# Banded local attention on eight cores: probability blocks placed by SP-queue transfers in place of ScalarE and VectorE copies

### Which function is being tuned?

```python
def local_attention(q, k, v):          # b, h, n, d; w = 32
    bq = q.reshape(b, h, nw, w, d)
    bk2, bv2 = look(bk), look(bv)      # each window with the window before it: 64 keys
    sim = einsum('bhwie,bhwje->bhwij', bq, bk2) * 8.0
    sim = where(mask, -max, sim)       # keys after the query, or over 32 before it
    attn = softmax(sim, -1)
    return einsum('bhwij,bhwje->bhwie', attn, bv2)

for i in range(6):
    x = attn_layer(shift_tokens(x), ...) + x     # l2-normed, rotated q and k, as above
    x = ffn_layer(shift_tokens(x), ...) + x      # layer norm, a * gelu(gate)
```

### What does the change do?

All copies into `band` and `band_past` are removed from ScalarE and VectorE. A new function of the SP queue, `place_blocks`, makes the same blocks with one transfer each, up to nine a unit; a transfer of a full block moves 32 partitions x 8 pieces of 128 B. The two counters of placed blocks become one that counts transfers. The order of the SP queue's other work is rearranged around it.

```diff
+            def place_blocks(w):
+                m = w // GROUPS
+                sp.wait_ge(transposed, w + 1)
+                need(sp, valued, w)
+                for q in range(min(WPT, WINS[m])):
+                    rows, nj = slice(WIN * q, WIN * (q + 1)), with_window(m, q)
+                    own, past = probs_t[rows, 0:nj, :, 1, :], probs_t[rows, 0:nj, :, 0, :]
+                    sp.dma_start(band[rows, 0:nj, :, WIN * q:WIN * (q + 1)], own).then_inc(placed, 16)
+                    if q:
+                        sp.dma_start(band[WIN * (q - 1):WIN * q, 0:nj, :, WIN * q:WIN * (q + 1)], past).then_inc(placed, 16)
+                if TL[m] > 1:
+                    sp.dma_start(band[P - WIN:P, 0, :, P:SPAN], probs_t[0:WIN, 1, :, 0, :]).then_inc(placed, 16)
+                if has_past(m):
+                    q = WIN * past_block(m)
+                    sp.dma_start(band_past[q:q + WIN, PAST_BLOCKS.index(past_block(m)), :, :], probs_t[0:WIN, 0, :, 0, :])\
+                        .then_inc(placed, 16)
...
             def body(n, u, unit, step):        # the SP queue
 
+                unit(place_blocks, u - 2)
                 unit(keep_past_keys, u + 1)
+                unit(keep_past_keys, u)
+                unit(keep_past_keys, u + 2)
+                unit(place_blocks, u - 1)
+                unit(load_parts, u + 1)
+                unit(load_parts, u + 2)
                 unit(load_parts, u + 3)
-                unit(keep_past_keys, u)
                 unit(keep_past_keys, u + 3)
+                unit(place_blocks, u)
                 step(next_rotary, n)
-                unit(load_parts, u + 5)
-                unit(load_parts, u + 6)
-                unit(keep_past_keys, u + 6)
-
+                unit(place_blocks, u + 1)
...
             def heads(w):
-                pe.wait_ge(placed, 2 * (w + 1))
-                pe.wait_ge(placed_too, w + 1)
+                pe.wait_ge(placed, 16 * blocks_placed(w))
...
-            def place_own(w):                  # ScalarE; place_past(w) goes too
...
             def transpose_probs(w):
-                need(dve, placed, 2 * w)
-                need(dve, placed_too, w)
+                need(dve, placed, 16 * blocks_placed(w - 1))
...
-            def place_own(w):                  # VectorE
```

More of the change, by code:

```diff
@@ L53 @@
 FIRST_MASK, NEXT_MASK = range(2)
-PLACED_TOO = 1
 KEYS_TOO = 2
@@ L146, in past_copies, with block_copies, blocks_placed @@
     return sum(has_past(m) for m in range(n + 1))
+def block_copies(m):
+    wins = min(WPT, WINS[m])
+    return wins + (wins - 1) + (TL[m] > 1) + has_past(m)
+def blocks_placed(w):
+    return sum(block_copies(x // GROUPS) for x in range(w + 1))
 def need(eng, sem, count):
@@ L266, in macaron @@
         rows_summed, sums_inverted, normed = sem("rows_summed"), sem("sums_inverted"), sem("normed")
-        transposed, placed, placed_too = sem("transposed"), sem("placed"), sem("placed_too")
+        transposed, placed = sem("transposed"), sem("placed")
         valued, o_saved, v_proj, v_saved = sem("valued"), sem("o_saved"), sem("v_proj"), sem("v_saved")
@@ L394, in body @@
             def body(n, u, unit, step):
+                unit(place_blocks, u - 2)
                 unit(keep_past_keys, u + 1)
+                unit(keep_past_keys, u)
[3 more added lines that the diff above has]
+                unit(load_parts, u + 2)
                 unit(load_parts, u + 3)
-                unit(keep_past_keys, u)
                 unit(keep_past_keys, u + 3)
+                unit(place_blocks, u)
                 step(next_rotary, n)
-                unit(load_parts, u + 5)
-                unit(load_parts, u + 6)
-                unit(keep_past_keys, u + 6)
+                unit(place_blocks, u + 1)
+            sp.wait_ge(cleared, CLEARED)
             emit(body, 0)
@@ L811, in some_values @@
                 run(V[0:m, n % 3, j, V_HALF * half:V_HALF * (half + 1)], pV[0:m, :], ACT.Copy).then_inc(v_saved, 1)
-            def place_own(w):
[L815 to L837, removed]
             def place_keys(w):
@@ L927, in body @@
                 unit(guess_lengths, u)
-                unit(place_own, u - 2)
                 unit(some_values, u, 1)
-                unit(place_past, u - 2)
                 unit(square_keys, u + 1)
@@ L938, in body @@
                 unit(some_values, u + 1, 0)
-                unit(place_own, u - 1)
-                unit(place_past, u - 1)
                 unit(exponentials, u)
@@ L947, in body @@
                 unit(guess_lengths, u + 2)
-                unit(place_own, u)
-                unit(place_past, u)
                 step(keep_centred, n - 1)
@@ L962, in body @@
                 step(gates, n - 1)
-                unit(place_own, u + 1)
                 step(next_input, n + 1)
-                unit(place_past, u + 1)
                 unit(exponentials, u + 2)
```

### What did one profiled run look like?

The page is one execution under the profiler, slowest core; times in us unless marked ns, Lnnn a source line. Parts: engine busy times, 40 slices in busy tenths (PEclk is TensorE's granted clock), DMA queues, the critical chain, the costliest instruction groups (busy, mean ns, idle before and its releaser), DMA issues.

```text
span 1063.4 us, 30572 instructions; the slowest of 8 cores (1055.1 to 1063.4 us)
## 1 busy us (share of the span) xinstructions
PE 944.9 (89%) x11104; PEld 715.8 (67%) x11104; DVE 824.3 (78%) x2053; ACT 843.1 (79%) x1936; POOL 487.3 (46%) x463
## 2 busy tenths in 40 slices
PE   2889999999999999999867679999999999999995
PEld 1667767777777677777654457777777777777674
DVE  2798888888888889888724487787877987878782
ACT  2488898989888989889842368888888889888874
POOL 5454636545545555554500154444544544544330
PEclk9999999999999999999988789999989999999896
DMA  7310130040031022022200040050130220410100
GB/s 245 94 29 3 34 89 2 2 118 5 3 98 24 2 61 62 2 61 62 81 1 1 0 116 7 2 121 2 42 81 2 62 62 2 103 20 2 17 7 8
DMA packets 65475, 46.10 MB, mean 43 GB/s; under 512 B 52016, under 2 KB 53808, under 8 KB 65072
## 3 DMA queue, kind: packets, MB, share of 16 engines
q1 hardware_dynamic: 65328, 44.15, 16.8%
HBM read 37.67 MB, written 0.18 MB: 36 GB/s over the span
## 4 chain that ended last, share of the span: by engine, by line
PE 63%; ACT 12%; issue 11%; DVE 10%; DMA 1%; POOL 1%; SPq 1%; DVEq 0%; ACTq 0%; POOLq 0%
PE psum L559 13%; PE psum L597 6%; PE psum L423 6%; PE psum L584 5%; PE psum L433 5%; PE psum L483 4%; PE psum L639 4%; PE psum L486 4%; PE psum L484 3%; ACT squares L854 3%; PE psum L666 2%; ACT band L835 2%; PE psum L517 2%; DVE q_terms L1115 2%; PE psum L519 1%
## 5 line engine op out<-in xcount | busy, mean ns | idle before, releaser
L1351 POOL TENSOR_TENSOR probs<-probs,inv_sum 128x512 f32<-128x512 f32 (+1 forms) x96 | 89.8, 935 | 332.0 <-DVE inv_sum L1076 332.0
L559 PE MATMUL psum<-khat,q_rotated 128*32 128x256 f32 x2608 | 168.5, 389 | 11.7 <-issue 11.7
L483 PE MATMUL psum<-xs,wqk_split 128*128 128x256 f32 (+2 forms) x384 | 124.0, 323 | 28.4 <-ACT xs L784 21.5
L1359 POOL TENSOR_TENSOR k_rotated<-k_terms 128x512 f32<-128x512 f32 (+2 forms) x96 | 107.1, 1116 | 77.7 <-DVE k_terms L1115 77.7
L1366 POOL TENSOR_TENSOR q_rotated<-q_terms 128x512 f32<-128x512 f32 (+2 forms) x96 | 106.9, 1114 | 70.0 <-DVE q_terms L1115 69.7
L559 PEld LDWEIGHTS psum<-khat,q_rotated 128*32 128x32 f32 x2608 | 82.5, 111 | 70.6 <-issue 29.9
L1115 DVE SCALAR_TENSOR_TENSOR k_terms<-psum,vecs,rotary 128x512 f32<-128x512 f32 (+2 forms) x192 | 118.0, 656 | 4.1 <-ACT squares L854 3.9
L1344 POOL TENSOR_TENSOR probs<-probs,inv_q 128x512 f32<-128x512 f32 (+1 forms) x96 | 89.8, 936 | 64.7 <-DVE probs L1106 64.0
L486 PE MATMUL psum<-xs,wqk_split 128*128 128x256 f32 (+2 forms) x384 | 113.2, 295 | 5.7 <-DVE xs L1037 5.7
L1115 DVE SCALAR_TENSOR_TENSOR q_terms<-psum,vecs,rotary 128x512 f32<-128x512 f32 (+2 forms) x192 | 117.9, 655 | 0.0
L820 ACT ACTIVATE band<-probs_t 32x256 f32<-32x256 f32 (+1 forms) x288 | 109.3, 380 | 9.1 <-DVE probs_t L1085 4.9
(11 more groups left out here) (136 smaller groups left out, 2050.9 us busy)
## 6 DMA issues: line engine op xcount, KB each, us to landing
wqk<-w_qk_dram SPq DMA_DIRECT2D x48, 256.0 KB, 6.0
wv<-w_v_dram SPq DMA_DIRECT2D x12, 512.0 KB, 6.3
wo<-w_o_dram SPq DMA_DIRECT2D x12, 512.0 KB, 5.1
khat<-khat SPq DMA_DIRECT2D x48, 128.0 KB, 3.6
rotary<-rot_dram SPq DMA_DIRECT2D x2, 2048.0 KB, 12.6
w<-w_dram SPq DMA_DIRECT2D x12, 341.0 KB, 5.9
w<-w_dram SPq DMA_DIRECT2D x12, 192.0 KB, 6.7
V<-mask_dram SPq DMA_DIRECT2D x1, 768.0 KB, 5.8
```

The costliest lines, as they stand in the source:

```text
L483: mm(out, high, xs[:, 0, 0:TOK[n]], start=True, stop=False)
L559: last = mm(bank[WIN * q:WIN * (q + 1), j * width:(j + 1) * width], qr[:, ab, WIN * i:WIN * (i + 1)], khat[:, gw, ab, :, WIN * i:WIN * (i ...
```

### What were the times without the change?

| what | value |
|---|---|
| time, median of 3 runs | 1065.62 us (1063.9 to 1065.92) |
| profiled execution, its own time | 1065.19 us |
| span of the slowest core in the profile | 1063.4 us |
| TensorE busy | 944.9 us, 89% |
| ScalarE (ACT) busy | 843.1 us, 79% |
| VectorE (DVE) busy | 824.3 us, 78% |
| GpSimd (POOL) busy | 487.3 us, 46% |
| chain that ended last | PE 63%, ACT 12%, issue 11%, DVE 10% |
| DMA packets | 65475, of which 52016 under 512 B |

### What was expected?

TensorE was taken to bound mid-step, a chain through ScalarE and VectorE the step boundary. 1065.6 - 48 + 42 + 55 gave about 1115 us, lowered to 1108 because some delays fall into existing waits; range 1030 to 1185.

### What happened to the run time?

New time over old: 1.1955, so slower.

1274.63 us (1266.79 to 1281.86) against 1065.68 us: ratio 1.1955, 95% interval 1.1923 to 1.1987, some 209 us slower. The direction was forecast, the size was not: 1274.63 us lies far above the range of 1030 to 1185 us.

The account below looks back on a forecast made before the run.

Parts of the forecast that it names:

- The latency of a unit's blocks: From a unit's transpose to its band matmuls: eight blocks on the SP queue take about 5 us, which about fits.
- Past keys and weights behind one another in the queue: SP queue: past keys late behind blocks in odd steps, 42 us; blocks late behind weights in even steps, 55 us.
- The gain from a freed ScalarE: ScalarE around the step boundary: without the copies, 2 us a step gained over 24 steps, 48 us.
- the prediction's best case: SP queue: weights and blocks don't delay each other, past keys arrive in time, 1025 us; faster overall got 0.30.

### Why was the prediction right in direction and far too low?

The main cause of the 209 us is the number of transfers on one queue. Each of the new transfers holds the SP queue for about 0.6 us, at 16 as at 32 KB, a unit needs eight or nine (792 in 96 units), and the blocks reach TensorE about 8 us after the transpose. The queue's order is the second cause. The prediction took its loss from the order alone. With only the order mended the kernel took 1.1136 times the time before, still some 121 us more. So the direction came out right for the smaller of two reasons, which is partly luck.

**The latency of a unit's blocks: the step that failed.** The prediction put eight blocks at about 5 us after the transpose, 3.2 us of it from their 128 B pieces at the rate of a keys transfer, and concluded that this "about fits". The issue, not the pieces, sets the series. In the trace after, the 16 KB transfers (L396) and the larger ones (L392, mostly 32 KB) have the same median issue, 0.595 us (count: min/median/max ns, first and last start in us):

```profile
L392 SPq DMA_DIRECT2D band<-probs_t x384: 585/595/2110, 47.1 to 1247.2; - x192
...
L396 SPq DMA_DIRECT2D band<-probs_t x72: 585/595/1760, 52.7 to 1211.5; - x72
```

In a unit of the trace after whose transpose ended at 421.09, eight issues with their gaps took 5.1 us, the ninth transfer landed 2.9 us after its issue, and TensorE began 8.0 us after the transpose, where 5 were counted. Up to 440 us it began 7.4 to 8.3 us after the transpose in every unit whose blocks it waited for and that stood behind no weights. The issue could be read before: the past-keys transfers of the kernel before, the nearest thing to the new ones, had a median issue of 0.606 us:

```profile
L372 SPq DMA_DIRECT2D khat<-khat x48: 593/606/1519, 59.0 to 1009.8; - x48
```

Only their time to landing was used. The size of the term was shown from both sides. With blocks split in two, 464 issues more for the same bytes, the kernel took 1530.18 us, some 238 us longer, of which TensorE's slower clock is a part. With 288 of the 792 issues moved to ScalarE's queue it took 1193.9 us, 91 us (0.085 of the time before) less. The Trainium skill's "Perfetto Trace Analysis", section DMA Optimizations, says that balancing transfers over several issuing engines may help where generating their descriptors is the bottleneck; the run with two queues agrees, with those 91 us. The Trainium skill's "DMA: Bandwidth & Descriptors", section Issuing engines are not separate DMA queues, says that this saves only the sequencer's time to start a transfer, "usually small relative to the DMA itself"; here that time was 0.595 us beside 1.9 us from issue to landing, and a series of eight outlasted the landing.

**A late block delays the next unit too.** The prediction treated each late block as a delay that TensorE pays once. TensorE's order puts the query and key lengths behind the band matmuls, VectorE needs them ahead of its next transpose, and that transpose starts the next series. VectorE's timeline after, then the band matmuls that follow, from TensorE's:

```profile
431.26 0.29 DVE L1159 TENSOR_SCALAR norm<-psum 128x128 f32<-128x128 f32 x1 [1.94 <-PE psum L466]
431.47 0.70 DVE L1082 STREAM_TRANSPOSE probs_t<-probs 128x512 f32<-128x512 f32 x1
...
439.87 0.31 PE L611 MATMUL psum<-band_past,V 128*64 128x32 f32 x4 [2.16 <-DMA band_past<-probs_t]
```

The band matmuls of the unit before came at 429.12, so the next transpose came only at 431.47, and its blocks were late again: TensorE idled 2.16 us until 439.87. So the series lay on the path unit after unit, and the chain charges SP issues 20% of the span.

**Past keys and weights behind one another in the queue.** The prediction let past keys land late behind the blocks, for 42 us, and blocks land late behind the next layer's weights, for 55 us, 97 in all. With the keys moved ahead of the blocks and the weights behind them, and nothing else changed, the kernel took 1199.63 us, 87 us less. The sum came near; what each half was worth is not shown, as one run made both moves. The traces give the waits. VectorE's 59.4 us and ScalarE's 36.6 us of waits for past keys went. In ten steps of the trace after, the blocks of the first unit stood behind weights and their issues began 2.8 to 3.2 us late; TensorE waited for them in eight of the ten, 0.4 to 6.2 us and 23.8 us in all. With the order mended it waited in one of these ten units, 3.0 us. One of the eight (weights issued, then the band matmuls):

```profile
341.44 0.81 SPq L355 DMA_DIRECT2D wqk<-w_qk_dram  x2
...
352.60 2.19 PE L616 MATMUL psum<-band,V 128*64 128x160 f32 x16 [3.67 <-DMA band<-probs_t]
```

**The gain from a freed ScalarE.** 48 us were forecast (the prediction's best case, 1025 us, holds only some 41 of them). ScalarE's work did fall by 245 us, but its time went into waits: for band matmuls 128.2 us, 5.5 before. With the queue's order mended and three blocks of a unit issued by ScalarE's queue, the kernel was still 1.0374 times the one before (1.0223 to 1.0525), and TensorE waited 52.6 us for blocks. No gain of that size shows; what the relief is worth without the transfers' waits was not measured.

**The clock, left out.** TensorE's busy time grew by 65.1 us with the same matmuls. Its mean granted clock on the profiled core fell from 0.952 to 0.895; busy time times clock is about the same, 900 and 904 us. Behind 3.46 us of idle time in the trace after, 16 band matmuls took 2.19 us; in the unit before, behind 1.86 us, they took 1.20 us, as in a unit without a wait:

```profile
378.04 1.20 PE L616 MATMUL psum<-band,V 128*64 128x160 f32 x16 [1.86 <-DMA band<-probs_t]
...
391.21 2.19 PE L616 MATMUL psum<-band,V 128*64 128x160 f32 x16 [3.46 <-DMA band<-probs_t]
```

The granted clock was 1.00 from 385 to 388 us, and 0.50, the lower of its two levels (1.2 GHz), from 391.2 to 395.4 us. So some waits cost a second time, and a sum of waits alone stays too low.

**What fell.** That one buffer of the band made placing and band matmuls take turns: with two buffers the kernel took 1268.53 us, some 18 us less, though 273.6 us of the queue's waits carried that name. What makes up the last 40 us, in the kernel with the order mended and two queues, was not tried further; its five or six issues a unit on the SP queue and their landing still stand in its chain with 7% and 11%.

### What carries over to other kernels?

Before copies become transfers, multiply their number by the issue time of the queue's present transfers (0.6 us here, against 0.38 us for most of the ScalarE copies that they replaced) and add one landing; compare that with the time from producer to consumer, not with the bytes alone. On this short path the same bytes in more transfers cost more, and a second issuing queue shortened the series. Whatever joins an in-order queue should stand behind what others wait for sooner, and a wait in TensorE's stream can be paid again in its clock.

### What did the runs show of the hardware?

The median issue of a transfer from on-chip memory to on-chip memory took 0.59 to 0.66 us for 128, 256 or 1024 pieces of 128 B on the SP queue, and 0.63 us on ScalarE's; halving the bytes of the blocks' transfers did not shorten it (0.595 and 0.601 us). From issue to landing a block took 1.8 us at 16 KB and 1.9 us at 32 KB, in the median. The weights' transfer `wo` was issued in 0.328 us before and in 0.573 us after, in a queue with many more transfers, so 0.6 us is not the issue of every transfer; why was not tested.
